# A context's power-of-two scale: TensorE and VectorE in place of a round trip through DRAM

**Profiler page.** One profiled execution on the slowest core, in us unless ns is written; L12 is line 12 of the kernel. 1 busy time (PEld: TensorE's weight loads), 2 busy tenths in 40 slices (PEclk: granted clock), 3 DMA queues, 4 the chain that ended last, 5 costly groups with the idle time before them and its releaser, 6 DMA issues.

```text
span 3352.1 us, 65140 instructions
## 1 busy us (share of the span) xinstructions
PE 2689.1 (80%) x18960; PEld 1217.3 (36%) x18960; DVE 2387.2 (71%) x3533; ACT 1901.1 (57%) x2689; POOL 1565.9 (47%) x2328
## 2 busy tenths in 40 slices
PE   1578888888988888888888888888988898888763
PEld 1443334333433343333333333333433343333210
DVE  5266778777877777787777778777877787777662
ACT  0236556556655665565566566656665565566552
POOL 1333455445544554554454455445544554454323
PEclk9889889899998998898899999899998999898776
DMA  2233444344434433443443344343434443444311
GB/s 73 57 86 78 81 89 97 83 92 87 99 83 91 87 93 81 91 92 81 89 88 87 89 92 93 87 89 85 99 83 89 87 96 80 89 94 85 74 51 28
DMA packets 552555, 282.71 MB, mean 84 GB/s; under 512 B 411297, under 2 KB 501537, under 8 KB 552481
## 3 DMA queue, kind: packets, MB, share of 16 engines
q1 hardware_dynamic: 552480, 281.79, 38.2%
HBM read 112.28 MB, written 85.49 MB: 59 GB/s over the span
## 4 chain that ended last, share of the span: by engine, by line
PE 50%; DMA 20%; DVE 11%; ACT 8%; issue 8%; POOL 2%; SPq 1%; ACTq 0%; DVEq 0%; POOLq 0%
PE bank L930 19%; DMA xb<-x 16%; PE pv L1055 10%; PE st L1042 5%; PE mx L1028 5%; PE bank L1064 3%; ACT pp L612 3%; DVE nm L772 2%; PE bank L923 2%; ACT x L671 2%; PE bank L979 2%; DMA ctx_squares<-css 1%; DVE x L870 1%; DVE st L844 1%; DVE x L853 1%
## 5 line engine op out<-in xcount | busy, mean ns | idle before, releaser
L612 ACT ACTIVATE pp<-st,esc 128x1024 f32<-128x1024 f32 x1024 | 1137.6, 1111 | 578.4 <-PE st L1042 573.1
L772 DVE TENSOR_REDUCE nm<-mx 128x2 f32<-128x1024 f32 x1024 | 1245.9, 1217 | 183.8 <-PE mx L1028 181.8
L1055 PE MATMUL pv<-pp,vT 128*32 128x512 f32 x4096 | 591.6, 663 | 2.6 <-ACT pp L612 2.1
L1042 PE MATMUL st<-qp,kp 50*128 50x512 f16 x2048 | 404.2, 391 | 59.4 <-ACT pp L612 54.2
L1028 PE MATMUL mx<-kp,qp 48*128 48x512 f16 x2048 | 411.2, 398 | 44.6 <-DVE nm L772 42.1
L815 DVE TENSOR_TENSOR xT_l<-bank,xT_h 128x512 fp32r<-128x512 f32 x64 | 44.3, 692 | 462.1 <-ACT xT_h L629 462.1
L923 PE MATMUL bank<-ident,xb 128*128 128x128 f32 x256 | 70.4, 430 | 377.4 <-DMA xb<-x 375.8
L930 PE MATMUL bank<-w_h,xT_h 128*128 128x512 f32 x768 | 360.4, 469 | 5.9 <-DVE xT_l L815 5.6
L624 ACT ACTIVATE junkt<-csb 128x128 bf16<-128x128 f32 x64 | 19.8, 309 | 550.0 <-DMA csb<-ctx_squares 550.0
L930 PE MATMUL bank<-w_l,xT_h 128*128 128x512 f32 x768 | 311.6, 406 | 0.0
L930 PE MATMUL bank<-w_h,xT_l 128*128 128x512 f32 x768 | 309.9, 403 | 0.0
(11 more groups left out here) (133 smaller groups left out, 4980.5 us busy)
## 6 DMA issues: line engine op xcount, KB each, us to landing
qp<-q_rows SPq DMA_DIRECT2D x256, 96.0 KB, 2.2
kp<-k_rows SPq DMA_DIRECT2D x256, 96.0 KB, 2.2
xb<-x SPq DMA_DIRECT2D x64, 256.0 KB, 9.1
x_rows<-x SPq DMA_DIRECT2D x64, 256.0 KB, 2.2
cx<-ctx SPq DMA_DIRECT2D x64, 256.0 KB, 2.7
q_rows<-qpl SPq DMA_DIRECT2D x64, 256.0 KB, 2.8
k_rows<-kpl SPq DMA_DIRECT2D x64, 256.0 KB, 2.1
x<-x_rows SPq DMA_DIRECT2D x64, 256.0 KB, 2.6
```

Source lines behind the costliest of these rows:

```text
L612: a.activation(pp[:, unit % 2, 2 * l:2 * (l + 1), :], st[:], ACT.Exp, scale=esc[b.i][:])\
L772: v.tensor_reduce(cols, mx[:], AX.X, ALU.max, negate=True).then_inc(mx_free, 1)
L1042: last = t.matmul(st[:, q, :], kp[b.i][rows, p, i * P:(i + 1) * P], qp[b.i][rows, p, :], start=True, stop=True)
L1055: last = t.matmul(pv[32 * j:32 * j + 2 * XD, :], vT[b.i][:, i, GROUPS * j + g, :], pp[:, unit % 2, j, :], start=(i == 0), stop=(i == KC - 1))
```

**Old kernel.**

- median of three runs: 3321.68 us (3320.62 to 3330.62)
- the profiled execution: 3353.84 us, its span 3352.1 us
- busy, share of the span: PE 80%, DVE 71%, ACT 57%, POOL 47%
- DMA moved: 282.71 MB, mean 84 GB/s

**Computes.**

```
x1 = layernorm(x  + self_attention(x))           # 16 heads, rope, causal window
x2 = layernorm(x1 + cross_attention(x1, ctx))    # 8 heads over the feature axis; ctx is key and value
y  = layernorm(x2 + ffn(x2))                     # blockwise fp8 quantise and dequantise, one 512x512 product
```

**Change tried.** The sum over the partitions is made by a TensorE product of a 128x128 matrix of ones with `css`, which leaves the total in every partition of a PSUM bank (a new turn, `ct`). VectorE makes the power from the bits of that float: the integer times -0.5 plus a constant, `CTX_TOP`, of which the exponent bits are kept. `st_css`, `ld_css`, `ctx_total` and `ctx_pow` are gone. The tables of all five engines and the assignment of turns to the three banks are written anew. The core of the diff, with the whole new tables:

```diff
+    CTX_TOP = float(2 * ONE_BITS + 2 * CTX_BITS + ONE_BITS) / 2 * 2 ** 23
-    css_d = nc.dram_tensor("ctx_squares", [BATCH, TOK, 1], F32, kind="Internal").ap()
...
         SP_STEPS = steps("""
-            ld_kp:1@4 turn_parts:0@1 ld_cx:0@3 st_qpl:0@3 turn_parts:1@1 st_css:0@3 ld_x:0@0
-            ld_css:0@3 turn_xd:0@7 st_kpl:0@3 st_out:0@8 ld_qp:0@3 st_sh1:0@1 ld_kp:0@3 ld_sh1:0@1
-            ld_x2r:0@6 st_sh2:0@4 ld_sh2:0@4 ld_qp:1@3 st_x2:0@2""")
+            st_qpl:0@4 turn_xd:0@8 st_kpl:0@4 ld_qp:0@4 st_sh1:0@2 ld_kp:0@4 ld_sh1:0@2 ld_x2r:0@7
+            st_sh2:0@5 ld_sh2:0@5 st_out:0@8 ld_kp:1@4 ld_qp:1@4 turn_parts:0@1 ld_cx:0@3
+            turn_parts:1@1 st_x2:0@3 ld_x:0@0""")
         POOL_STEPS = steps("""
-            quant_round:0@7 quant_round:1@7 quant_round:2@7 layer_rstd:0@2 ctx_pow:0@3 xd_low:0@7
-            ctx_scale:0@3 context_low:0@3 cross_scale:1@6 mean_square:0@0 rope_sum:0@0 part_low:0@0
-            mean_square:1@0 layer_rstd:1@6 mask:0@1 mask:1@1 layer_rstd:2@7 rope_sum:1@0 mask:2@1
-            mask:3@1 cross_scale:0@5 query_low:0@2 part_low:1@0 oT_low:0@1 quant_unit:0@6""")
+            ctx_scale:0@3 layer_rstd:0@2 xd_low:0@7 context_low:0@3 mean_square:0@0 rope_sum:0@0
+            cross_scale:0@5 layer_rstd:2@7 mean_square:1@0 part_low:0@0 mask:0@1 mask:1@1
+            layer_rstd:1@6 rope_sum:1@0 mask:2@1 mask:3@1 part_low:1@0 query_low:0@2 cross_scale:1@5
+            oT_low:0@1 quant_unit:0@6 quant_round:0@6 quant_round:1@6 quant_round:2@6""")
         ACT_STEPS = steps("""
...
+            ctx_square:0@3 probs:6@5 probs:7@5 context_high:0@3 probs:8@5 xd_high:0@7 xT_high:0@0
+            layernorm:0@2 probs:9@5 probs:10@5 square:0@0 probs:11@5 probs:12@5 probs:13@5 square:1@0
+            self_probs:0@1 part_high:0@0 probs:14@5 layernorm:2@7 self_probs:1@1 probs:15@5
+            query_high:0@2 value:0@0 probs:0@4 self_probs:2@1 probs:1@4 self_probs:3@1 part_high:1@0
+            probs:2@4 layernorm:1@6 probs:3@4 oT_high:0@1 probs:4@4 context_out:0@3 probs:5@4""")
         DVE_STEPS = steps("""
...
+            cross_max:5@4 self_recip:0@2 self_norm:0@2 cross_max:6@4 quant_scale:0@7 cross_max:7@4
+            quant_magic:0@7 cross_max:8@4 ctx_exp:0@3 add_self:0@2 cross_max:9@4 self_max:0@1
+            self_max:1@1 cross_max:10@4 xT_low:0@0 self_max:2@1 cross_max:11@4 self_max:3@1
+            cross_max:12@4 self_shift:0@1 cross_max:13@4 cross_turn:0@5 ctx_inv:0@4 cross_max:14@4
+            rope_terms:0@0 cross_max:15@4 add_ffn:0@7 cross_shift:0@4 cross_max:0@3 add_cross:0@6
+            cross_max:1@3 cross_max:2@3 rope_terms:1@0 cross_max:3@3 cross_turn:1@5 cross_max:4@3""")
         PE_STEPS = steps("""
...
+            cross_scores_T:2@5 cross_scores:5@4 self_pv:2@2 self_pv:3@2 cross_scores:6@4
+            cross_scores_T:3@5 context_T:0@4 cross_pv:0@5 cross_scores_T:4@5 cross_pv:1@5
+            cross_scores:7@4 cross_scores_T:5@5 proj_o:0@2 proj_o:1@2 cross_scores:8@4
+            cross_scores_T:6@5 proj_o:2@2 ctx_sum:0@3 proj_o:3@2 cross_scores_T:7@5 cross_pv:2@5
+            cross_scores:9@4 cross_scores_T:8@5 self_scores:0@1 self_scores:1@1 self_scores:2@1
+            cross_scores_T:9@5 cross_scores:10@4 x_T:0@0 self_scores:3@1 cross_pv:3@5
+            cross_scores:11@4 proj_q:0@0 proj_q:1@0 cross_scores_T:10@5 cross_scores:12@4 proj_q:2@0
+            proj_q:3@0 cross_scores:13@4 cross_scores_T:11@5 ffn:0@7 proj_k:0@0 cross_scores:14@4
+            cross_scores_T:12@5 cross_pv:4@5 ffn:1@7 cross_scores:15@4 ffn:2@7 ffn:3@7 proj_k:1@0
+            proj_k:2@0 cross_scores_T:13@5 cross_scores:0@3 proj_k:3@0 self_scores_T:0@1 cross_pv:5@5
+            cross_pv:6@5 cross_scores_T:14@5 cross_scores:1@3 proj_v:0@0 proj_v:1@0 self_scores_T:1@1
+            cross_scores_T:15@5 cross_scores:2@3 proj_v:2@0 self_scores_T:2@1 proj_v:3@0
+            cross_scores:3@3 cross_scores_T:0@4 cross_pv:7@5 self_pv:0@1 cross_scores_T:1@4
+            cross_scores:4@3 self_pv:1@1 self_scores_T:3@1""")

         BANK = {
-            "xT": 2, "q": 2, "k": 1, "v": 0, "s1m0": 2, "s1m1": 0, "s1m2": 1, "s1m3": 0, "s1t0": 2,
-            "s1t1": 2, "s1t2": 1, "s1t3": 1, "pvo": 2, "pvs": 0, "wo": 1, "vT": 0, "ffn": 0}
+            "xT": 2, "q": 2, "k": 0, "v": 2, "s1m0": 2, "s1m1": 0, "s1m2": 1, "s1m3": 0, "s1t0": 1,
+            "s1t1": 1, "s1t2": 1, "s1t3": 1, "pvo": 2, "pvs": 0, "wo": 2, "vT": 1, "ffn": 1, "ct": 1}
...
+                    (ones[:], 1.0), (sums_of[:], 0.0), (qkn[0][:, :, 3, :], 0.0), (qkn[1][:, :, 3, :], SHIFT_UNIT)]:
...
             def ctx_square(b, _):
                 act.wait_ge(d_cx, b.n(16, 16))
-                act.wait_ge(d_css_stored, b.n(16, 0))
+                act.wait_ge(*full("ct", b, -1))
...
             def ctx_exp(b, _):
-                dve.wait_ge(s_cpow, b.n(1, 1))
+                dve.wait_ge(*full("ct", b))
+                v.tensor_scalar(cbits[:], at("ct")[:, 0:1].bitcast(I32), -0.5, CTX_TOP, ALU.mult, ALU.add)\
+                 .then_inc(bank_free[BANK["ct"]], 1)
+                dve.wait_ge(*freed("ct", b))
                 dve.wait_ge(s_kl, b.n(1, -1))
+                v.tensor_scalar(sc[b.i][:].bitcast(I32), cbits[:], EXP_BITS, None, ALU.bitwise_and).then_inc(s_sc, 1)
...
+            def ctx_sum(b, _):
+                pe.wait_ge(s_css, b.n(1, 1))
+                pe.wait_ge(*before("ct", b))
+                t.matmul(at("ct")[:, 0:1], ones[:], css[:], start=True, stop=True).then_inc(bank_full[BANK["ct"]], 1)
```

More of the change, by code:

```diff
@@ L78, in post_ln_decoder_kernel @@
         rope = sb("rope", [P, 2, NH, 2, HH])
[L79 removed]
+        junk, junkc = sb("junk", [P, D], BF16), sb("junkc", [P, D], BF16)
         qkn = [sb(f"qkn{i}", [P, NH, P // HD, HD], F16) for i in range(2)]
@@ L105, in post_ln_decoder_kernel @@
         sh2T = sb("sh2T", [P, 2 * NC], F16)
-        css, csb, ctot, cpow = sb("css", [P, 1]), sb("csb", [P, P]), sb("ctot", [P, 1]), sb("cpow", [P, 1])
+        css, cbits, ones = sb("css", [P, 1]), sb("cbits", [P, 1], I32), sb("ones", [P, P])
         sc = [sb(f"sc{i}", [P, 1]) for i in range(2)]
@@ L190, in post_ln_decoder_kernel @@
+            cross_scale:0@5 layer_rstd:2@7 mean_square:1@0 part_low:0@0 mask:0@1 mask:1@1
+            layer_rstd:1@6 rope_sum:1@0 mask:2@1 mask:3@1 part_low:1@0 query_low:0@2 cross_scale:1@5
+            oT_low:0@1 quant_unit:0@6 quant_round:0@6 quant_round:1@6 quant_round:2@6""")
         ACT_STEPS = steps("""
-            value:0@1 probs:0@5 self_probs:2@2 probs:1@5 self_probs:3@2 probs:2@5 layernorm:1@7
-            part_high:1@1 probs:3@5 oT_high:0@2 probs:4@5 context_out:0@4 ctx_square:0@3 probs:5@5
@@ L193, in post_ln_decoder_kernel @@
[L193 to L196, removed]
-        DVE_STEPS = steps("""
[L198 to L203, removed]
@@ L204, in post_ln_decoder_kernel @@
-        PE_STEPS = steps("""
[L205 to L217, removed]
@@ L219, in post_ln_decoder_kernel @@
         BANK = {
-            "xT": 2, "q": 2, "k": 1, "v": 0, "s1m0": 2, "s1m1": 0, "s1m2": 1, "s1m3": 0, "s1t0": 2,
-            "s1t1": 2, "s1t2": 1, "s1t3": 1, "pvo": 2, "pvs": 0, "wo": 1, "vT": 0, "ffn": 0}
+            "xT": 2, "q": 2, "k": 0, "v": 2, "s1m0": 2, "s1m1": 0, "s1m2": 1, "s1m3": 0, "s1t0": 1,
+            "s1t1": 1, "s1t2": 1, "s1t3": 1, "pvo": 2, "pvs": 0, "wo": 2, "vT": 1, "ffn": 1, "ct": 1}
         OPENS = {("x_T", 0): "xT", ("proj_q", 0): "q", ("proj_k", 0): "k", ("proj_v", 0): "v",
-                 ("self_pv", 0): "pvo", ("proj_o", 0): "wo", ("context_T", 0): "vT", ("ffn", 0): "ffn"}
+                 ("self_pv", 0): "pvo", ("proj_o", 0): "wo", ("context_T", 0): "vT", ("ffn", 0): "ffn",
+                 ("ctx_sum", 0): "ct"}
@@ L317, in at @@
             return banks[BANK[name]]
-        U_CONST = 3 + 1 + 2 + 4 + 3 + KC
+        U_CONST = 3 + 1 + 2 + 4 + 4 + KC
         wf_rows = (x2, x3, yout, o1)
@@ L356, in ld_cx @@
                 sp.dma_start(cx[:], ctx_in[b.idx()]).then_inc(d_cx, 16)
[L358 to L368, removed]
             def st_kpl(b, _):
@@ L465, in _ @@
             run(sp, SP_STEPS, {
-                "ld_x": ld_x, "ld_cx": ld_cx, "st_css": st_css, "ld_css": ld_css, "st_kpl": st_kpl, "st_qpl": st_qpl,
+                "ld_x": ld_x, "ld_cx": ld_cx, "st_kpl": st_kpl, "st_qpl": st_qpl,
                 "ld_kp": ld_kp, "ld_qp": ld_qp, "turn_parts": turn_parts, "st_sh1": st_sh1, "ld_sh1": ld_sh1,
@@ L531, in mask @@
                                  pattern=[[0, HC], [1, P]], channel_multiplier=-1).then_inc(s_masked, 1)
[L533 to L540, removed]
             def ctx_scale(b, _):
@@ L594, in _ @@
                 "mean_square": mean_square, "layer_rstd": layer_rstd, "rope_sum": rope_sum,
-                "part_low": part_low, "mask": mask, "ctx_pow": ctx_pow, "ctx_scale": ctx_scale,
+                "part_low": part_low, "mask": mask, "ctx_scale": ctx_scale,
```

(4 more changed lines are left out.)

6 lines of the change are left out of this document (1 added, 5 removed).

**After the run.** Faster: a run takes 15.0% less time than it did.

The changed kernel takes 2829.92 us (median of 8 runs, 2817.94 to 2832.8) where the kernel before takes 3323.58 us (8 runs): 0.8504 of its time, 95% interval 0.8487 to 0.8521. The forecast was 2887 us, within 2815 to 3010. The gain is 494 us where 437 were forecast; the time lies near the lower end of the range. The profiled execution took 2817.66 us, its span 2815.7 us.

A forecast was written before the change was run, and what follows sets the result against it. TensorE's stall for x, held behind the css store, was the loss: 48.48 - 6.13 - 1.5 + 0.45 + 0.3 = 41.6 us a slot, 399 us over 58 slots plus 40 at the ends, giving 2887 us, range 2815 to 3010.

The forecast's parts named there:

- What makes x late, and what it costs: TensorE's stall at x_T: the small css store ahead on the queue holds x's load; removing it saves 6.13 us a slot.
- How the store does it: On the DMA queue: x's load is held until css lands at about 2290.1, then takes some 3.0 us, like a load alone.
- The granted clock: TensorE work behind the x stall ran at a lowered clock; full speed saves 1.5 us a slot, bounds 0 and 1.7.
- ctx_sum: Added fp32 product on TensorE, two instructions with weight loads: costs 0.45 us a slot, bounds 0.28 and 1.11.
- st_x2 ahead of ld_x: The 256 KB x2 store, moved right in front of x's load, delays x's landing by 0.3 us, between 0 and 2.2.
- The check by VectorE: Slot length from VectorE's side: 48.48 less its wait of 7.50 plus 0.45 gives 41.4 us.
- The moves: Steps and banks reordered in the engines' tables: together zero, plus or minus 1.2 us a slot.
- The rival of a better order: New order also removes TensorE's 1.24 us idle outside the stall: about 40.4 us a slot, 2807 us; chance 0.14.
- The ends: Outside the 58 steady slots, css round trips on the chain of waits go: 40 us saved, bounds 20 and 53.
- Two tight engines: TensorE and VectorE, alternating on mx banks, lack slack: about 43.5 us a slot, 3006 us; chance 0.22, shared with late load.
- No effect on x: x's load is late for another reason, so the stall stays and ctx_sum adds: 3308 to 3328 us; chance 0.05.
- a wait of TensorE for ctx_square that lasts: ctx_sum blocks TensorE's queue if ctx_square is late, each microsecond costing 58 us; 9 us late gives about 3370; chance 0.03.

The follow-up runs named there:

- e3: Changed kernel with the css store of 128 four-byte values, read by nobody, put back ahead of ld_x: 3284.54 us, 0.9807 of the kernel before.
- e4: As e3, but the store moves 64 bytes of a constant tile from each partition instead of four: 2822.79 us, 0.843 of the kernel before.
- e9: e3 plus 20 useless TensorE products in front of x_T's wait for x: 3160.36 us, 0.9479 of the kernel before.
- e6: Kernel before, its orders and banks kept, with the new TensorE sum and VectorE power, beside the changed kernel: 2820.62 us, 0.8465 of the kernel before.
- e7: Changed kernel without the TensorE mask products ahead of the self scores whose maxima are taken: 2814.63 us, 0.8453 of the kernel before.
- e11: As e7, with context_high moved behind probs:8 and part_high:1 behind probs:2 in ScalarE's table: 2850.06 us, 0.8544 of the kernel before.
- e8: Kernel before, DRAM trip kept with css in a 16-column tile; ctx_total, ctx_pow and ctx_exp moved later: 2918.09 us, 0.8767 of the kernel before.

**Why the prediction was right, and where it was not.**

*What makes x late, and what it costs.* Right. The store of four-byte rows alone brings the stall back (e3), wider rows take it away (e4), and the load behind it lands in 2.7 us. The term of 6.13 us a slot came out as forecast: 355.7 us of wait are 1.1.

*How the store does it.* Read too simply. The prediction has the load held until css has landed, at about 2290.1, and then take the 3.0 us of a load by itself. This is the window of the kernel before from the load's issue to that landing (GB/s in the last column); nothing else was issued in it:

```profile
2283.62:2290.10 6.48, 2.82 (x27) 1.28 (x23) 4.13 (x6) 1.51 (x2) 2.15 (x5) 0.96 0.46 27
```

27 GB/s for 6.48 us are packets of 175 thousand of the load's 262 thousand bytes that begin in it. So the load starts while the store is under way, and is drawn out; that its end lies 3.0 us behind css is no sign of a whole load moved after it. The Trainium skill, "DMA: Bandwidth & Descriptors", has both rules that the prediction set against each other. By "Two DMAs through the same engine are not ordered" a later descriptor starts without waiting for an earlier one's writes; the trace agrees, with these bytes. By "Queues, rings and completion order" the load's completion comes behind the store's write; the order of landing agrees in this slot, but a third of the bytes sets out only after 2290.1, so it wasn't the signal alone that was late. Why rows of four bytes take 8.5 us, and by what they slow the load beside them, stays open.

*The granted clock.* Right in kind, too small: 1.5 us a slot taken (bounds 0 and 1.7). TensorE's busy time fell by 1.83 us a slot with ctx_sum's 0.13 to 0.21 added in, so the clock gave back about 2.0, an estimate from the two steady windows; the slowed groups shown sum to 1.8. The 2.50 of e9 are the price of e3's stall, behind which the clock stays at 0.50 for 5.7 us. In the slot that the prediction read, the mean of 0.57 over 3.93 us mixes both levels.

*ctx_sum.* 0.45 us taken, 0.13 to 0.21 measured. A product with one column starts and ends between two others without a wait; neither the 0.28 of my lower bound nor a restart is to be seen, as its weight loads start at 1505.31, beside the product ahead. ctx_exp's two steps take 0.159 and 0.154 us. ctx_sum doesn't wait for ctx_square, as priced, but for 0.5 us once.

*st_x2 ahead of ld_x.* 0.3 us taken, 0.02 measured: x's wait is 1.1 us in 50 slots. The working names 0.3 twice, for ctx_exp and for st_x2, and the sum has it once; I read it as st_x2's, as ctx_exp was priced as covered. The check by VectorE added 0.45, which is TensorE's price of ctx_sum, where VectorE's own new work was put at 0.3.

*The moves.* Zero taken, with plus or minus 1.2 us: 0.38 us a slot gained, given back at the end. The rival of a better order thus came true in the steady part, in small. In the old orders (e6) TensorE is idle for 1.07 us a slot (the row's 52.9 us in 49.6 slots of 40.33):

```profile
500.00:2500.00 2000.00, 1947.11 (x14769) 897.83 (x14766) 1813.62 (x2731) 1454.48 (x1985) 1171.56 (x1685) 1.00 0.41 106
```

Before it was 1.24 outside the stall, in the new orders it is 0.66. So most of that idle time was no consequence of the stall, and the moves took out 0.4 us of it; the new orders then need 19 us more for the last elements (400 against 381). That the moves count zero in the whole time is luck: the forecast named neither of the two effects. Here a part failed that the time alone would have hidden: the measured 2829.92 us lies below the forecast's own range of 2843 to 2945, and slots of 39.9 us below its 41 to 42, where I had put a better order. But the old orders do as well in the whole time (2820.62 us); the terms of the sum were off.

*The sum.* A slot is TensorE's busy time, its stall for x and its other idle time. From the rows of both windows the busy time fell by 1.83 us, the stall by 6.11, the other idle time by 0.60: 8.54 of the 8.55 between the two profiles. The forecast had 1.05 (1.5 less 0.45), 6.13 and -0.3, together 6.88. So of the shortfall 0.8 lies in the busy time (the clock about 0.5, ctx_sum about 0.3) and 0.9 in idle time (st_x2 0.3, and 0.6 that the moves and the stall's end took out and that was put at nothing).

*The ends.* 3353.84 - 2817.66 = 536 us between the profiled executions, less 58 x 8.55 = 496, leaves 40, as forecast, but partly by luck: without the 19 us that the new orders lose there it would have been some 59, an estimate from the two profiles and above the bound of 53. The medians differ by 494, since the profiled execution was 1% above the median before and 0.4% below it after. Carrying the ratio of before over to the forecast was a guess, and a lucky one: on the profiled executions 2915 us was forecast and 2817.66 measured, 97 us off, on the medians 57.

*The rivals.* Two tight engines: not at this size. VectorE's wait for mx fell from 2.3 to 1.4 us a slot (83.9 us in 58 slots). That neither has much slack left shows only in e7 and e11. No effect on x, and a wait of TensorE for ctx_square that lasts: neither came.

**What to carry to other kernels.**

When a transfer takes three times as long as others of its size, look at what was issued just ahead of it on the same queue: a store of one value from each partition, 512 bytes in all, cost this kernel about a seventh of its time. Sixteen columns in place of one, with three steps moved later to match, gave five sixths of the change's gain with the trip through DRAM kept (e8). Price a stall with the clock that it takes along, and test a suspected lock by putting it back into the faster kernel, as well as by opening it in the slower one, where a second lock may stand behind the first.

**What the runs showed of the hardware.**

A store to DRAM of 128 rows of four bytes lands in 8.5 us, of 128 rows of 64 bytes in 1.5 us. Twenty products without use, put into a stall of 5.1 us, made the kernel 109 us shorter by the ratios to the kernel before (0.9807 to 0.9479), although they take TensorE's time: behind them the granted clock is 1.00 in place of 0.50. A load of 256 KB issued 2 us behind the four-byte store lands in 9.1 us in place of 2.7, though it starts to move its bytes before the store has landed. A busy share of 98% did not make TensorE the only bound: 0.88 us a slot less work on it took 0.2 to 0.4 us off a slot.
